# Cross-attention and a mixture feed-forward on one core: four inner rows one expert apart, LoRA products on 32-row groups, second buffers between blocks, sums on VectorE

## The edit

- A *step* replaces the item. Four inner rows (`STREAMS`) are under way at once, each one expert behind the one before it: at step t row r works on expert (t - r) mod 8. A block has 16 steps, the whole 64 and 3 of run-out, all written out with no loop.
- B1 and t1 lie on four groups of 32 partitions, one group per expert of a half: 16 rows of the expert before and 16 of the expert. The sign sits in A1 (`a1X`). So the four LoRA products of a step have 32 rows each, on four row groups and in four banks. The mask and the masked copies `t1d` go; B1 is loaded twice, 15 transfers.
- Products are made for up to four rows by one instruction, and DVE also makes the sums, one step behind the products. GpSimd's part goes.
- `mix`, `t1` and `combB` have second buffers: output rows of a block are made during steps 5 to 11 of the next, its t1 at step 13 and its spreads (two experts each) at steps 14 to 17 of the block before.
- Layer norm and logits go block by block; A2 and B2 are copied by ScalarE; the product with the value scale no longer waits for x. The last block is stored in two halves.

```diff
@@ SyncE, load_ffn
-                        sp.dma_start(b1n[:, :, e, :], B1[e].rearrange("(c p) r -> p c r", p=P)).then_inc(fw_in, 16)
+                        for half, to in enumerate((e + 1, e)):
+                            if to < E:
+                                sp.dma_start(b1n[:, :, to // 4, to % 4, half, :], B1[e].rearrange("(c p) r -> p c r", p=P))\
+                                    .then_inc(fw_in, 16)
@@ GpSimd
-                pool.memset(mask_d[:], 0.0).then_inc(f_zero, 1)
...
-                        pool.affine_select(out=m, in_=m, compare_op=ALU.not_equal, fill=value, base=-r,
-                                           pattern=[[-R, E - step]], channel_multiplier=1).then_inc(f_zero, 1)
...
-            pool_after(pool)
@@ which rows are under way at a step
+        def members(t):
+
+            found = []
+            for r in range(STREAMS):
+                if 0 <= t - r < BLOCKS * BSTEPS:
+                    n = (t - r) // E
+                    found.append((r, n // 2, STREAMS * (n % 2) + r, (t - r) % E))
+            return found
@@ ScalarE, a step
-                    act.wait_ge(c_made, ITEMS * b + i + 1)
-                    act.activation(act_a[:, i % AR, :], psum[:, bank, 0:QB], ACT.Gelu_apprx_tanh, bias=b1c[:, f:f + 1])\
+                if t >= AR:
+                    act.wait_ge(c_made, products_until(t - AR))
+                for r, b, f, e in members(t):
+                    act.wait_ge(p_ready, items_until(t, r))
+                    act.activation(act_a[:, t % AR, r, :], psum[:, r, 0:QB], ACT.Gelu_apprx_tanh,
+                                   bias=b1c[:, f:f + 1]).then_inc(a_ready, 1)
@@ VectorE, products and sums
-                    dve.tensor_tensor(act_c[:, i % CR, :], act_a[:, i % AR, :], combB[:, e, :], ALU.mult)\
+                if t >= CR:
+                    dve.wait_ge(t2_done_c, t - CR + 1)
+                    if any(new for _, new in sums(t - 2)):
+                        dve.wait_ge(mixed, sums_until(t - 2))
+                for run in runs(t):
...
+                    dve.tensor_tensor(act_c[:, t % CR, r0:r1 + 1, :], act_a[:, t % AR, r0:r1 + 1, :],
+                                      combB[:, b % 2, E - 1 - e0:E - e1, :], ALU.mult).then_inc(c_made, 1)
...
+                        dve.tensor_tensor(to, to, act_c[:, t % CR, r0:r1 + 1, :], ALU.add).then_inc(mixed, 1)
@@ TensorE, a step
-                        pe.matmul(psum[:, bank, 0:QB], b1T[:, f * P:(f + 1) * P], t1d[:, e, :], start=False, stop=True,
+                for r, b, f, e in members(t):
+                    if e == 0:
+                        if t > r:
+                            pe.wait_ge(a_ready, items_until(t - 1, r))
+                        up(b, f)
+                for r, b, f, e in members(t):
+                    if e >= 1:
+                        pe.wait_ge(a_ready, items_until(t - 1, r))
+                    g = slice(32 * (e % 4), 32 * (e % 4) + 32)
+                    pe.matmul(psum[:, r, 0:QB], b1X[g, e // 4, f * P:(f + 1) * P], t1[g, b % 2, e // 4, :],
+                              start=False, stop=True, skip_group_check=True).then_inc(p_ready, 1)
+                if t >= T2_LAG:
+                    t2_batch(t - T2_LAG)
...
+                    for i in row_range(k):
+                        row(B - 1, i)
```

More of the change, by code:

```diff
@@ new lines, in sums, with items_until, products_until @@
+        def sums(t):
+            found = []
+            for run in runs(t):
+                new = [m for m in run if m[3] == 1]
+                old = [m for m in run if m[3] > 1]
+                found += [(part, part is new) for part in (old, new) if part]
+            return found
+        def items_until(t, r):
+            return sum(len(members(k)) for k in range(t)) + sum(m[0] <= r for m in members(t))
+        def products_until(t):
+            return sum(len(runs(k)) for k in range(t + 1))
@@ L528, in dve_after @@
+            for b in range(BLOCKS):
+                center(b)
+                if b >= 1:
+                    scale(b - 1)
+            scale(BLOCKS - 1)
             n = 0
@@ new lines, in result @@
+            def result(b, first, end):
+                dve.wait_ge(rows_ready, BLOCKS * b + end)
+                dve.tensor_tensor(res[:, first:end, :],
+                                  psum[0:SEQ, 6 + first // 2:6 + end // 2, :].rearrange("p a (s n) -> p (a s) n", n=D),
+                                  x1[:, BLOCKS * b + first:BLOCKS * b + end, :], ALU.add).then_inc(block_done, 1)
+            for t in range(FSTEPS):
+                product(t)
+                if t >= 1:
+                    add_to_mix(t - 1)
+                B = t // BSTEPS
+                if 1 <= B < BLOCKS and t % BSTEPS == ROWS_TO - 1:
+                    dve.wait_ge(out_stored, 16 * (B - 1))
+                    result(B - 1, 0, BLOCKS)
@@ L593, in pe_after @@
+            add_to_mix(FSTEPS - 1)
+            dve.wait_ge(out_stored, 16 * (BLOCKS - 1))
+            for half in range(2):
+                result(BLOCKS - 1, 2 * half, 2 * half + 2)
         def pe_after(pe):
@@ L631, in pe_after, with router @@
                 last.then_inc(o_proj, 1)
-            pe.wait_ge(ln2_step, 9)
+            def router(b):
+                pe.wait_ge(hT_ready, b + 1)
+                for t in range(BLOCKS * b, BLOCKS * (b + 1)):
+                    for c in range(DC):
+                        last = pe.matmul(psum[0:SEQ, 4, t * E:(t + 1) * E], hT[:, c, t * SEQ:(t + 1) * SEQ], wr[:, c, :],
+                                         start=(c == 0), stop=(c == DC - 1), skip_group_check=True)
+                last.then_inc(logits, 1)
             for b in range(BLOCKS):
+                pe.wait_ge(h_made, b + 1)
                 if b >= 1:
```

389 lines of the change are left out of this document (213 added, 176 removed).

## The program it belongs to

```python
h = layernorm(x)                                  # x already holds the attention's output
probs = softmax(h @ Wr + br)                      # (rows, 8)
w, idx = top_k(probs, 2)
combine = einsum('tk,tke->te', w, one_hot(idx))   # gate weight per row and expert, 0 for six of eight
base_h1 = h @ W1 + b1                             # 256 -> 1024
t1 = einsum('td,erd->ter', h, A1)                 # LoRA, rank 16 per expert
l1 = einsum('ter,efr->tef', t1, B1) * 2.0
a = gelu_tanh(base_h1[:, None, :] + l1)           # (rows, 8, 1024)
ca = a * combine[:, :, None]
mix = ca.sum(axis=1)
t2 = einsum('tef,erf->ter', ca, A2)
l2 = einsum('ter,edr->td', t2, B2) * 2.0
out = x + mix @ W2 + combine.sum(-1, keepdims=True) * b2 + l2
```

## Baseline

| | us |
|---|---|
| median of 3 runs | 8433.32 (8431.86 to 8435.04) |
| the profiled execution | 8431.64 |
| its span in the profile | 8429.8 |
| TensorE busy | 8040.4 (95%) |
| VectorE busy | 6627.4 (79%) |
| ScalarE busy | 5391.9 (64%) |
| GpSimd busy | 5189.8 (62%) |

### Profiler output for the unedited kernel

One profiled execution on the slowest core, in us unless ns is written; L12 is line 12 of the kernel. 1 busy time (PEld: TensorE's weight loads), 2 busy tenths in 40 slices (PEclk: granted clock), 3 DMA queues, 4 the chain that ended last, 5 costly groups with the idle time before them and its releaser, 6 DMA issues. The chain is left out here.

```text
span 8429.8 us, 176589 instructions
## 1 busy us (share of the span) xinstructions
PE 8040.4 (95%) x60394; PEld 2517.5 (30%) x60394; DVE 6627.4 (79%) x6516; ACT 5391.9 (64%) x12186; POOL 5189.8 (62%) x3571
## 2 busy tenths in 40 slices
PE   7957999999999999999999999999999999999688
PEld 4512222222222222222222222222222222222343
DVE  8985888888888888888888888888888888884566
ACT  2314777777777777777777777777777777777333
POOL 5765666666666666666666666666666666666356
PEclk9968999999999999999999999999999999999789
DMA  5663020202020201111110202020202020110000
GB/s 162 209 215 87 25 37 23 39 19 43 18 44 14 46 16 39 23 38 23 32 30 25 38 25 37 23 39 19 43 18 44 14 47 16 39 21 22 9 4 4
DMA packets 305513, 351.63 MB, mean 42 GB/s; under 512 B 66003, under 2 KB 286879, under 8 KB 295903
## 3 DMA queue, kind: packets, MB, share of 16 engines
q1 hardware_dynamic: 304788, 342.27, 17.5%
q10 hardware_dynamic: 42, 0.00, 0.0%
HBM read 263.57 MB, written 78.41 MB: 41 GB/s over the span
## 5 line engine op out<-in xcount | busy, mean ns | idle before, releaser
L1316 DVE TENSOR_REDUCE mpart<-psum 128x1 f32<-128x978 f32 (+1 forms) x5017 | 5686.0, 1172 | 1300.4 <-PE psum L1444 1202.0
L1202 ACT ACTIVATE y<-psum 128x400 f32<-128x400 f32 x11520 | 4978.3, 506 | 2013.1 <-PE psum L1532 2001.7
L1119 POOL TENSOR_SCALAR xh<-y 128x1600 f16<-128x1600 f32 x2880 | 4397.8, 1527 | 2699.7 <-PE psum L1512 1775.0
L1532 PE MATMUL psum<-QT,K 99*128 99x400 bf16 x11520 | 3107.3, 339 | 50.5 <-ACT y L1202 48.9
L1502 PE MATMUL psum<-y,ones 128*17 128x400 f32 x23040 | 2526.6, 505 | 0.0
L1532 PEld LDWEIGHTS psum<-QT,K 99*128 99x128 bf16 x11520 | 834.5, 97 | 2491.5 <-ACT y L1202 1972.2
L1444 PE MATMUL psum<-K,QS 48*128 48x489 bf16 x8334 | 1440.4, 379 | 88.0 <-DVE mpart L1316 34.4
L1512 PE MATMUL psum<-xh,vwin 128*16 128x400 f16 x11520 | 1015.5, 334 | 12.0 <-DMA vwin<-v_int 11.3
L1444 PEld LDWEIGHTS psum<-K,QS 48*128 48x128 bf16 x8334 | 362.7, 93 | 1038.6 <-issue 860.1
L1502 PEld LDWEIGHTS psum<-y,ones 128*17 128x17 f32 x23040 | 401.4, 95 | 723.0 <-issue 722.5
L1512 PEld LDWEIGHTS psum<-xh,vwin 128*16 128x16 f16 x11520 | 321.1, 90 | 631.4 <-issue 488.9
(11 more groups left out here) (187 smaller groups left out, 2490.1 us busy)
## 6 DMA issues: line engine op xcount, KB each, us to landing
K<-kT_parts SPq DMA_DIRECT2D x288, 240.0 KB, 8.4
vwin<-v_int SPq DMA_DIRECT2D x579, 80.0 KB, 1.9
K1X<-kT_parts SPq DMA_DIRECT2D x760, 45.8 KB
kT_parts<-part SPq DMA_DIRECT2D x135, 256.0 KB, 2.8
src<-in_ctx_dram SPq DMA_DIRECT2D x46, 512.0 KB, 4.2
v_float<-kv SPq DMA_DIRECT2D x45, 512.0 KB, 4.7
vin<-v_float SPq DMA_DIRECT2D x9, 2560.0 KB, 15.3
K<-kT_parts SPq DMA_DIRECT2D x32, 450.9 KB
```

What stands on the lines that cost most here:

```text
L1119: pool.tensor_scalar(xh[:, g % YR, :, :], y[:, g % YR, :, :], INT_STEP, 0.0, ALU.mult, ALU.add)\
L1202: act.activation(y[:, s % YR, j, :], s2_bank(tiles_before(h, b, c) + GT * s + j), ACT.Exp).then_inc(exp_done, 1)
L1316: dve.tensor_reduce(mpart[:, t, column], buf[:, :, 0:CHALF], AX.XY, ALU.max).then_inc(s1_free, 1)
L1532: pe.matmul(s2_bank(T + t), K3[0:MROW, c * REGION + t * P:c * REGION + (t + 1) * P], queries, start=True, stop=True).then_inc(s2_ready, 1)
```

## Timing with the edit

The edit saved 2.6% of the run time.

The changed kernel takes **8213.3 us** (median of 4 runs, 8210.96 to 8214.82), the kernel before 8433.9 (4 runs, 8431.86 to 8435.04). The ratio is 0.9738, with a 95% interval of 0.9722 to 0.9755. The profiled execution took 8214.82 us, of which 8212.9 are its span. So some 220 us are gone, where 227 were forecast.

A forecast was written before the change was run, and what follows sets the result against it. Behind attention, VectorE and GpSimd slowing each other and waits between blocks were taken as the limit. Last result 8177, store 4.3, loads 6.8 and clock 15 gave a span of 8203, with overheads 8206 us; range 8165 to 8295.

The forecast's parts named there:

- Loads, +6.8: SyncE's queue ahead of attention's second stretch: seven more B1 loads lengthen TensorE's wait by 6.8 us, bounds 0 and 13.7.
- Norm and router: Between attention and step 0: norm ends at 7865.9 instead of 7885.8, router starts at 7871.3, 34.3 us earlier.
- only the last block's share is left: Between norm's end and router: only the last block's logits and transposes remain, 5.4 us.
- VectorE, 3.4 us a step: Products and sums, both on VectorE: 27.2 us for eight steps, 3.4 us a step, 54.4 a block.
- TensorE's groups: Per step on TensorE: 0.80 us for four LoRA products (bounds 0.67 and 2.8), 0.75 for the four second ones.
- 68 us a block: Blocks 1 to 3: seven steps bound by TensorE, 36.9 us, nine by VectorE, 30.6; 204 us for three.
- +15 for the clock: Between blocks: steps 14 and 15 at 1.2 GHz take 5.8 us instead of 3.4; 15 us over three blocks.
- the other nine are VectorE's: Blocks 1 to 3: the nine steps besides 5 to 11 are paced by VectorE, 30.6 us.
- Rival 1: TensorE's steps: every change of shape empties the array, 0.48 us a step, 19 us in 67 steps: 8225; chance 0.15.
- Rivals 2 and 4: TensorE's LoRA products: serial row groups, 8310 us, chance 0.10; serial with clock down, 8700, chance 0.05 together with rival 5.
- Rival 3: Between blocks: clock stays at 1.2 GHz from step 12 to next block's step 3, 75 us not 15: 8266; chance 0.15.
- rival 5: VectorE's pieces: still 1.31 us each because GpSimd is not the cause, 8570 us; chance 0.05 together with rival 4.

The follow-up runs named there:

- the last run: Changed kernel with all 41 loads late, logits ahead of next block's transposes, x in four loads, early output rows for samples 0 and 2: 8185.3 us.

## Review

### Why the prediction was right

The total came out 7 us above the forecast, but that closeness is in part luck: terms that were wrong cancelled, above all in the blocks.

- **Loads, +6.8.** Attention ended 9.2 us later in the profiled execution and 6.8 on the mean of eight profiles with fifteen loads, against the one profile of before; within the bounds. In the profiled execution the wait began 1.2 us later and grew by 5.2 (the queue by 12.93 - 7.81 = 5.1). The other 2.7 lie behind it, where the granted clock was 0.50 until 759 and in the kernel before 1.00 from 748 on.
- **Norm and router.** The norm ended 2 us sooner than forecast (7873.0 against 7865.9 and attention's 9.2). Behind it the router began after 9.5 us, not 5.4. The step that failed is "only the last block's share is left". The norm delivers blocks 2 and 3 one behind the other, 1.34 us apart. Since each block's logits (L747) stand behind the next block's transposes (L757), the logits of three blocks and the transposes of block 3 lie behind its end. In the last run the logits go first and two blocks' are left, but there TensorE waits twice 0.93 us for ScalarE's copies, so the order gave 0.2 us.

```profile
7870.40 1.22 DVE L601 TENSOR_TENSOR attn<-attn,st2n 100x1024 f32<-100x1024 f32 x1
7871.74 1.22 DVE L601 TENSOR_TENSOR attn<-attn,st2n 100x1024 f32<-100x1024 f32 x1
7873.07 2.72 PE L747 MATMUL psum<-wr,hT 128*100 128x8 f32 x16
7875.64 1.57 PE L757 MATMUL psum<-identf,attn 100*128 100x100 f32 x8
7877.01 5.39 PE L747 MATMUL psum<-wr,hT 128*100 128x8 f32 x32
7882.43 0.29 DVE L625 TENSOR_TENSOR lg<-psum,br_r 100x128 f32<-100x128 f32 x1 [9.46 <-PE psum L747]
```

- **VectorE, 3.4 us a step.** Right to a few per cent: products and sums of 1600 columns take 1825 and 1819 ns, and steps with both begin 3.48 us apart (7925.42 to 7928.90 in the first block). The reason given, mutual slowing, was right in kind: the two engines take turns. Alone it is worth 41 us, not the whole.
- **TensorE's groups.** 0.88 us for the four LoRA products (0.80 forecast), 0.79 for the second ones (0.75), 1.44 to 1.54 for a pair of W1 (1.34). The estimate of 0.87 us from the speedup of packed tiles in the Trainium skill ("TensorE: Matmul & The Clock Gate", measured speedup vs the span model) agrees with the 0.88.
- **68 us a block, and +15 for the clock.** The sum of 219 came out at 219.7, but by other terms, which is luck. Two steps failed. The first is +15: of the three places between blocks the clock fell at one only, ahead of the third block, and cost some 1.6 us there. The base row at 8029.22 took 2.78 us to the next kind's start instead of 1.54. In the run with late loads it fell at two of the three. Why it falls where it does is not shown.

```profile
8017.00:8035.00 18.00, 18.00 (x87) 7.54 (x88) 15.44 (x12) 11.29 (x22) 0.00 (x0) 0.91 0.08 24
```

```profile
8029.22 2.85 PE L784 MATMUL psum<-hT,w 128*128 128x400 f32 x4
8032.00 1.35 PE L836 MATMUL psum<-t,b1X 32*128 32x400 f32 x8
```

The second is "the other nine are VectorE's": the blocks took 73 to 74 us. Steps 0 to 3 took 17.4 us, not 13.6. Spread, base row and both groups are 4.75 us of TensorE, more than VectorE's 3.4 even by the forecast's own prices (1.34 + 1.34 + 0.80 + 0.75 = 4.2), which it added up for the block but not for these steps. Step 3 waits 1.38 us for a gelu, a sign of being wrong in its last line. Steps 5 to 11, which it did give to TensorE, took 38.2 us for 36.9.
- **Block 0**, 61.3 us for 56: the first product began 4.9 us after step 0, where 2 were forecast, and the rest took 56.4 for 54.4. The first gelu began at 7903.7, forecast near 7899, most of it from the router's wait. **Run-out and tail**, 29.6 us for 29; **store**, 3.0 for 4.3.
- **The rivals.** Rival 1's total (8225) is near, but not by its mechanism: a change costs 0.06 us. Rivals 2 and 4 are refuted for the change by its 0.88 us, and the run on one group shows what they would have cost together. Rival 3 fell with the clock of the blocks, rival 5 with VectorE's 1825 ns.

### What to carry over

When narrow products must run beside others, put them on different row groups before anything else is tuned: without that, the rest of the change gained nothing here (8439 us). Price every step on every engine, also those that "belong" to another: a spread and a base row in one step turned VectorE's steps into TensorE's. And look at what a queue issues ahead of the first load that the bounding engine waits for: 41 loads moved by one loop gave 20 us, of which some 15 had been lost in the kernel before as well.

### What the runs showed of the hardware

- VectorE's products and GpSimd's sums, both with two operands in SBUF, added up (1.82 + 3.4 us per 1600 columns) instead of overlapping, in wide pieces and in small ones. Whichever came second waited for the whole of the other: a product of 1200 columns took 4.79 us behind a sum, 1.40 without one. GpSimd was no second worker for them.
- TensorE busy without a gap was granted 0.65 to 0.79 when its 32-row products ran one at a time, and 0.97 to 1.00 when four ran side by side, with the same instructions.
- Products on 8 and on 32 rows of the array overlapped: in the run with pairs a spread at 7947.33 and a LoRA product at 7947.34 were under way together. It gave little: in the changed kernel such a mix of both took 2.32 us (8024.57 to 8026.89), where the two apart take 1.54 and 0.88.

```profile
7947.33 0.60 PE L777 MATMUL psum<-combT,sel_e 8*128 8x400 f32 x1
7947.34 0.88 PE L836 MATMUL psum<-t,b1X 32*128 32x400 f32 x3
```

- What stays open: why the clock fell at some places between blocks and not at others, and why the runs with the second products in pairs spread over 11 us.
